# One barrier in place of two between the stages of a six-stage transformer block: the semaphores of a finished stage are cleared by GpSimd inside the next stage

## The chip, the cores and the metric

The kernel runs on one core of one Trainium2 chip. The metric is the device time of one execution in microseconds (us), the median over runs; lower is better. The engines are PE (TensorE), DVE (VectorE), ACT (ScalarE), POOL (GpSimd) and SP (SyncE, which here issues all DMAs).

## The reference

The input x has 2 x 512 tokens of 512 features. Six layers follow each other, each of them a layer norm, a function of it and a sum with x:

```python
x = x + 0.5 * _L0_ffn_ref(_layernorm(x), ...)    # ffn_a: dense 512x512 plus top-2 of 8 LoRA experts of rank 16
x = x + _L0_attn_ref(_layernorm(x), ...)         # alibi: 32 heads of 16, causal, a bias by position
x = x + 0.5 * _L0_ffn_ref(_layernorm(x), ...)    # ffn_c: as ffn_a
x = x + 0.5 * _L1_ffn_ref(_layernorm(x), ...)    # ffn_d: silu(x1) * x2 with 512 inner features
x = x + _L1_attn_ref(_layernorm(x), ...)         # wide: 32 heads of 128, causal
x = x + 0.5 * _L1_ffn_ref(_layernorm(x), ...)    # ffn_f: as ffn_d
```

All is float32. A product is made of three matmuls of a high and a low part (`product`, lines 57 to 59).

## The kernel before

The whole of x stays in SBUF (`core.x`, 8 tiles of 128 tokens), and so do its normalised transpose in two parts (`core.xt_hi`, `core.xt_lo`) and a small buffer for natural weights (`core.nat`). Each layer is a *stage*: one `nc.Block` with a program written by hand for each of the five engines. Nothing is scheduled by a tool; the order on an engine is the order of its program, and engines wait for each other on counting semaphores. `build` makes the stages one after the other.

A block ends with a barrier of all engines: each engine drains and reports, POOL collects the reports and releases all. Behind it stands `end_stage`: POOL clears the stage's semaphores by ranges of numbers (line 92; ahead of each range it drains itself), and a second barrier of all engines (line 93) follows, so that no engine begins the next stage before its semaphores read zero. The first barrier carries the line of the block's `nc.Block`: 401 (ffn_a and ffn_c), 1465 (alibi), 661 (ffn_d and ffn_f), 1064 (wide). Between six stages there are five such boundaries, called boundary 1 to 5 here:

1. ffn_a to alibi
2. alibi to ffn_c
3. ffn_c to ffn_d
4. ffn_d to wide
5. wide to ffn_f

The first weights of a stage are loaded ahead, in the stage before it (`load_ahead_sp`), and the norm of the first four tiles is also made there. The semaphores that both stages use are *kept*: they are not cleared with the stage that made them. So behind a boundary PE can begin at once with transposes of the weights loaded ahead (line 1898 in alibi, 282 in the ffn stages), or in wide ACT with their high part (line 1027). The other loads are issued by SP when the next block begins.

What POOL does first in a stage differs:

- alibi: it sets 33 columns of `slope` (lines 1624 and 1629) and copies the biases (1631). PE transposes both (lines 2016 and 2018) between its weight transposes and its first projection, `q` of heads 0 to 7.
- ffn_c: `pool.sem_inc(s_const, 2)` (line 422), then an iota (423). PE's program in `lora_stage` begins with `pe.wait_ge(s_const, 2)`, ahead of its first transpose.
- ffn_d, wide, ffn_f: `norm_rstd_pool`, whose first instruction (line 146) waits until DVE has the moments (`mv`) of the last four tiles.

The stage alibi works in 16 steps over groups of four heads, called *quads*: PE makes scores (line 1979), ACT their exponentials (1702), POOL masks them (1649), and small DMAs (line 1509) carry each quad's shift of the exponent into its operands ahead of its scores.

Of the kernel before, what the change touches and what calls it, by code (L numbers as in the profile page):

```python
# [61 lines left out]
class Core:  # L62


    def __init__(self, nc, ctx):
        self.nc = nc
        self.ctx = ctx
        self.sems, self.kept, self.stages = [], [], []
        self.nat = self.sbuf("nat", [P, 4, D])
        self.x = self.sbuf("x", [P, NT, D])  # L70
        self.xt_hi = self.sbuf("xt_hi", [P, KT, B * S], F32R)
        self.xt_lo = self.sbuf("xt_lo", [P, KT, B * S], F32R)
        self.ident = self.sbuf("ident", [P, P])

        self.stats, self.mv = self.sbuf("stats", [P, NT, 6]), self.sbuf("mv", [P, NT, 2])
        self.rstd, self.power = self.sbuf("rstd", [P, NT]), self.sbuf("power", [P, NT])
        self.psum = ctx.enter_context(nc.psum_tensor("psum", [P, 8 * BANK], F32))
# [11 lines left out]
        pass  # L89

    def end_stage(self):
        self.nc.clear_and_free_semaphores(self.sems)
        self.nc.all_engine_barrier()
        self.sems, self.kept = self.kept, []

    def bank(self, n, columns=BANK):
        return self.psum[:, n * BANK:n * BANK + columns]
# [45 lines left out]
def rstd_pool(pool, n, half):  # L143
    core, cols = n.core, slice(half * TB, half * TB + TB)
    pool.wait_ge(n.s_mv, TB * (half + 1))
    pool.tensor_scalar(core.rstd[:, cols], core.mv[:, cols, 1], EPS, None, ALU.add).then_inc(n.s_sum, 1)
    pool.wait_ge(n.s_sum, half + 1)
    pool.tensor_tensor(core.rstd[:, cols], core.rstd[:, cols], core.power[:, cols], ALU.pow).then_inc(n.s_rstd, 1)
# [26 lines left out]
def norm_rstd_pool(pool, n):  # L175
    if n.begun:
        rstd_pool(pool, n, 1)
        return
    pool.memset(n.core.power[:], -0.5).then_inc(n.s_power, 1)
    pool.wait_ge(n.s_power, 1)  # L180
    for half in range(B):
        rstd_pool(pool, n, half)
# [34 lines left out]
class Weights:  # L217
# [12 lines left out]
    def range(self):  # L230
        return range(len(self.parts))
# [115 lines left out]
def lora_stage(core, name, w_base, b_base, w_router, a_stack, b_stack, norm, following, load_following, x_in=None):  # L347
    nc = core.nc
    with ExitStack() as ctx:
# [51 lines left out]
        with nc.Block() as block:  # L401
            @block.sync
            def _(sp):
                if x_in is not None:
                    for t in range(0, NT, X_TILES):
                        sp.dma_start(core.x[:, t:t + X_TILES, :],
                                     x_in[t // TB].rearrange("(t p) c -> p t c", p=P)[:, t % TB:t % TB + X_TILES, :]
                                     ).then_inc(s_x[t // X_TILES], 16)
                weights_load_sp(sp, w)
                sp.wait_ge(w.s_t, len(DOWN_PARTS))  # L410
                load_ahead_sp(sp, load_following, following.s_nat)

            @block.gpsimd
            def _(pool):
                if x_in is not None:

                    pool.memset(core.ident[:], 0.0).then_inc(s_const, 1)
                    pool.wait_ge(s_const, 1)
                    pool.affine_select(out=core.ident[:], in_=core.ident[:], compare_op=ALU.not_equal, fill=1.0,
                                       base=0, pattern=[[-1, P]], channel_multiplier=1).then_inc(s_const, 1)  # L420
                else:
                    pool.sem_inc(s_const, 2)
                pool.iota(rank[:], pattern=[[0, TB], [-1, EXPERTS]], base=EXPERTS, channel_multiplier=0,
                          allow_small_or_imprecise_dtypes=True).then_inc(s_const, 1)
                norm_rstd_pool(pool, norm)

                pool.wait_ge(w.s_load[BIAS], 16)
                pool.tensor_scalar(half_bias[:], bias[:], 0.5, None, ALU.mult).then_inc(s_bias, 1)
                pool.wait_ge(s_bias, 1)
                for t in range(NT):  # L430
                    pool.wait_ge(norm.s_xn, t + 1)
                    pool.tensor_tensor(core.x[:, t, :], core.x[:, t, :], half_bias[:], ALU.add).then_inc(s_xb, 1)
                rstd_pool(pool, following, 0)
                pool.wait_ge(norm.s_t, NT)
                for t in FIRST_HALF:
                    xn_of(pool, following, t)
# [181 lines left out]
def swiglu_stage(core, name, w12, b12, w3, b3, norm, following, load_following, out=None):  # L618
    nc = core.nc
    with ExitStack() as ctx:  # L620
# [40 lines left out]
        with nc.Block() as block:  # L661
            @block.sync
            def _(sp):
                weights_load_sp(sp, w)
                if out is None:
                    sp.wait_ge(w.s_t, 4)
                    load_ahead_sp(sp, load_following, following.s_nat)
                if out is not None:
                    for t in range(NT):
                        sp.wait_ge(s_out, t + 1)  # L670
                        sp.dma_start(out[t // TB, (t % TB) * P:(t % TB + 1) * P, :], core.x[:, t, :]).then_inc(s_store, 16)
                    sp.wait_ge(s_store, 16 * NT)

            @block.gpsimd
            def _(pool):
                norm_rstd_pool(pool, norm)

                pool.wait_ge(w.s_load[B3], 16)
                pool.tensor_scalar(half_bias[:], bias[:], 0.5, None, ALU.mult).then_inc(s_bias, 1)
                pool.wait_ge(s_bias, 1)  # L680
                for t in range(NT):
                    pool.wait_ge(norm.s_xn, t + 1)
                    pool.tensor_tensor(core.x[:, t, :], core.x[:, t, :], half_bias[:], ALU.add).then_inc(s_xb, 1)
                if out is None:
                    rstd_pool(pool, following, 0)
                    pool.wait_ge(norm.s_t, NT)
                    for t in FIRST_HALF:
                        xn_of(pool, following, t)
# [277 lines left out]
def wide_stage_of_pairs(core, name, wq, wkv, wo, norm, following, load_following):  # L966
# [28 lines left out]
    with ExitStack() as ctx:  # L995
# [68 lines left out]
        with nc.Block() as block:  # L1064
            @block.sync
            def _(sp):
                for w in "vo":
                    load(sp, w, 0)
                for w in "qkv":
                    sp.wait_ge(s_wlo[w], 1)  # L1070
                    load(sp, w, 1)
                with sp.Fori(0, pairs - 2) as i:
                    for w in "oqkv":
                        ahead = 1 if w == "o" else 2
                        sp.wait_ge(s_wlo[w], i + ahead)
                        load(sp, w, i + ahead)
                sp.wait_ge(s_wlo["o"], pairs - 1)
                load(sp, "o", pairs - 1)
                for w in "qk":
                    sp.wait_ge(s_wlo[w], pairs)  # L1080
                load_ahead_sp(sp, load_following, following.s_nat)

            @block.gpsimd
            def _(pool):
                def pair(i):
                    for step in steps(i):
                        if step[0] == "load":
                            weights_lo(pool, step[1], i if step[1] == "o" else i + 1)

                norm_rstd_pool(pool, norm)  # L1090
                causal_mask_pool(pool, mask, s_mask, None)
                weights_lo(pool, "v", 0)
                run(pool, pair)
                rstd_pool(pool, following, 0)
# [314 lines left out]
def alibi_stage(core, name, w_qkv, b_qkv, w_out, b_out, norm, following, load_following):  # L1409
    nc = core.nc  # L1410
    scale = HD ** -0.5
    with ExitStack() as ctx:
# [52 lines left out]
        with nc.Block() as block:  # L1465
# [131 lines left out]

            @block.gpsimd
            def _(pool):
                def blocks_pool(pool):  # L1600

                    pool.memset(row_keys[:], FAR).then_inc(s_blocks, 1)
                    pool.memset(row_queries[:], 1.0).then_inc(s_blocks, 1)
                    done = 2
                    first = BLOCK * (BLOCKS - 1)
                    for tile, base, step, row, fill in (
                            (row_keys, first, 1, -BLOCK, 0.0), (row_queries, -first - 1, -1, BLOCK, 0.0),
                            (row_keys, -first + BLOCK - 1, -1, BLOCK, 0.0), (row_queries, -BLOCKS, 0, 1, 1.0),
                            (row_keys, SHIFT - 1, 0, -1, 1.0)):
                        pool.wait_ge(s_blocks, done)  # L1610
                        for strip in range(2):
                            rows = tile[64 * strip:64 * strip + 64, :]
                            pool.affine_select(out=rows, in_=rows, compare_op=ALU.is_ge, fill=fill, base=base,
                                               pattern=[[step, S]], channel_multiplier=row).then_inc(s_blocks, 1)
                        done += 2
                    pool.wait_ge(s_blocks, done)
# [498 lines left out]
```

## Time and profile before

| what | value |
|---|---|
| time, median of 3 runs | 1625.23 us (1624.03 to 1630.71) |
| the profiled execution's own time | 1631.95 us |
| its span, first to last instruction | 1630.1 us |
| mean granted TensorE clock in it | 0.976 of full |

The profile is of one execution, and rows below are in us from the start of its span unless marked ns. An instruction whose engine has a q behind its name (POOLq, SPq) is run by the engine's sequencer: drains, semaphore waits and updates, range clears. PEld is the weight load of PE.

### The profile page before, as it was taken

What the parts mean: (1) busy time and instruction counts of PE and PEld (TensorE: products, weight loads), DVE (VectorE), ACT (ScalarE), POOL (GpSimd) and SP (SyncE); (2) the same over time, 40 slices, a digit from 0 to 9 for tenths busy, and PEclk for the clock granted to TensorE, in tenths of its full rate; (3) what the DMA queues carried; (4) which work ended last, traced back from release to release, by engine and by line L of the source; (5) the groups of instructions that cost most, each with busy time, mean ns of one, the idle gap of its engine ahead of it and who ended that gap; (6) DMA issues with size and microseconds to landing.
All of it is one profiled execution on the core that took longest, in us unless ns stands there. A gap on an engine that the chain in (4) does not pass through costs nothing. (4 is left out here: it accounts for less than half of the span.)

```text
span 1630.1 us, 24977 instructions
## 1 busy us (share of the span) xinstructions
PE 1554.9 (95%) x8874; PEld 1266.6 (78%) x8874; DVE 937.3 (58%) x2435; ACT 647.8 (40%) x1297; POOL 329.3 (20%) x348
## 2 busy tenths in 40 slices
PE   7899997978988999999999999999999999999899
PEld 6675543566867888888888888888888888888777
DVE  6667776466345656556556565565565655655652
ACT  2235664322313434534434445344344453443331
POOL 3313443342221201202102012021020120210030
PEclk9999996889989999999999999999999999999999
DMA  3165664121101101101101011011010110110011
GB/s 110 53 167 155 189 195 138 66 66 52 33 16 50 52 14 39 51 0 51 39 13 51 13 39 51 0 51 39 13 51 13 39 51 0 51 39 1 1 59 52
DMA packets 79318, 88.13 MB, mean 54 GB/s; under 512 B 16328, under 2 KB 49360, under 8 KB 79264
## 3 DMA queue, kind: packets, MB, share of 16 engines
q1 hardware_dynamic: 79264, 87.42, 18.2%
q8 instruction: 32, 0.52, 0.1%
q14 instruction: 22, 0.18, 0.0%
HBM read 68.04 MB, written 19.23 MB: 54 GB/s over the span
## 5 line engine op out<-in xcount | busy, mean ns | idle before, releaser
L1031 POOL TENSOR_TENSOR wide_wo_lo<-wide_stage_o,wide_wo_hi 128x1024 fp32r<-128x1024 f32 x16 | 38.3, 2391 | 722.2 <-ACT wide_wo_hi L1027 722.2
L57 PE MATMUL psum<-wide_wv_hi,xt_hi 128*128 128x256 f32 x512 | 145.9, 285 | 1.4 <-DVE wide_v_lo L1160 1.4
L58 PE MATMUL psum<-wide_wv_lo,xt_hi 128*128 128x256 f32 x512 | 142.7, 279 | 0.0
L59 PE MATMUL psum<-wide_wv_hi,xt_lo 128*128 128x256 f32 x512 | 142.6, 279 | 0.0
L864 ACT ACTIVATE wide_probs<-wide_probs,wide_shift 128x128 f32<-128x128 f32 (+3 forms) x256 | 140.8, 552 | 4.2 <-DVE wide_shift L855 4.2
L905 ACT ACTIVATE wide_pt_hi<-psum 128x1280 fp32r<-128x1280 f32 x64 | 79.4, 1241 | 149.1 <-PE psum L898 149.1
L1792 DVE CUSTOM_DVE_ANT_0 alibi_scrap<-psum,alibi_mask 128x512 f32<-128x512 f32 (+3 forms) x256 | 111.3, 486 | 43.3 <-PE psum L1947 42.9
L1153 DVE TENSOR_TENSOR x<-psum,x 128x512 f32<-128x512 f32 x126 | 86.8, 689 | 46.1 <-PE psum L59 42.7
L851 DVE CUSTOM_DVE_ANT_0 wide_probs<-psum,wide_mask 128x128 f32<-128x128 f32 (+3 forms) x256 | 110.4, 488 | 0.0
L57 PE MATMUL psum<-xt_hi,wide_wq_hi 128*128 128x512 f32 x256 | 104.0, 406 | 6.5 <-DVE wide_wq_lo L1031 3.9
L1702 ACT ACTIVATE alibi_probs<-psum 128x1024 f32<-128x1024 f32 (+1 forms) x96 | 84.8, 883 | 61.7 <-PE psum L1979 61.4
L57 PE MATMUL psum<-wide_wo_hi,wide_o_hi 128*128 128x512 f32 x256 | 107.0, 418 | 1.7 <-DVE wide_o_lo L1160 1.7
L1160 DVE TENSOR_TENSOR wide_v_lo<-psum,wide_v_hi 128x256 fp32r<-128x256 f32 x128 | 54.2, 424 | 94.4 <-ACT wide_v_hi L1120 94.4
L876 DVE TENSOR_SCALAR wide_probs<-wide_probs,wide_inv 128x128 f32<-128x128 f32 (+3 forms) x256 | 104.8, 447 | 2.3
L58 PE MATMUL psum<-xt_lo,wide_wq_hi 128*128 128x512 f32 x256 | 102.6, 401 | 0.0
L59 PE MATMUL psum<-xt_hi,wide_wq_lo 128*128 128x512 f32 x256 | 102.4, 400 | 0.0
L58 PE MATMUL psum<-wide_wo_lo,wide_o_hi 128*128 128x512 f32 x256 | 101.8, 398 | 0.0
L59 PE MATMUL psum<-xt_hi,wide_wk_lo 128*128 128x512 f32 x256 | 101.1, 395 | 0.0
L57 PE MATMUL psum<-xt_hi,wide_wk_hi 128*128 128x512 f32 x256 | 101.0, 394 | 0.0
L58 PE MATMUL psum<-xt_lo,wide_wk_hi 128*128 128x512 f32 x256 | 101.0, 394 | 0.0
L59 PE MATMUL psum<-wide_wo_hi,wide_o_lo 128*128 128x512 f32 x256 | 100.5, 393 | 0.0
L1120 ACT ACTIVATE wide_v_hi<-psum 128x256 fp32r<-128x256 f32 x128 | 48.9, 383 | 127.2 <-PE psum L59 127.2
(337 smaller groups left out, 4013.2 us busy)
## 6 DMA issues: line engine op xcount, KB each, us to landing
nat<-L_attn_wq SPq DMA_DIRECT2D x32, 256.0 KB, 3.0
nat<-L_attn_wkv SPq DMA_DIRECT2D x16, 512.0 KB
wide_stage_v<-L_attn_wkv SPq DMA_DIRECT2D x16, 512.0 KB, 3.8
wide_stage_o<-L_attn_wo SPq DMA_DIRECT2D x16, 512.0 KB
alibi_ka<-alibi_k_rows SPq DMA_DIRECT2D x32, 200.0 KB
alibi_qa<-alibi_q_rows SPq DMA_DIRECT2D x32, 192.0 KB
alibi_q_rows<-alibi_q_hi SPq DMA_DIRECT2D x16, 256.0 KB, 3.1
alibi_k_rows<-alibi_k_hi SPq DMA_DIRECT2D x16, 256.0 KB, 3.1
```

What stands on the lines that cost most here:

```text
L57: pe.matmul(out, w_hi, x_hi, start=first, stop=False)
L58: pe.matmul(out, w_hi, x_lo, start=False, stop=False)
L59: return pe.matmul(out, w_lo, x_hi, start=False, stop=last)
L851: dve.tensor_tensor_reduce(out=un.probs[:, r, at], in0=un.scores()[:, at], in1=added[:, at], scale=1.0, scalar=LOW, op0=ALU.add, op1=ALU.m ...
L864: act.activation(un.probs[:, r, at], un.probs[:, r, at], ACT.Exp, bias=un.shift[:, r, qt:qt + 1], scale=un.scale, accum_out=un.sums[:, r, ...
L876: dve.tensor_scalar(un.probs[:, r, at], un.probs[:, r, at], un.inv[:, r, qt:qt + 1], None, ALU.mult).then_inc(un.s_probs, 1)
L905: act.activation(un.pt_hi[:, u % 2, :], un.probs_t(), ACT.Copy).then_inc(un.s_pt_hi, 1)
L1120: act.activation(hi, un.dense(slot(i, step))[:, 0:width], ACT.Copy).then_inc(un.s_dense_hi, 1)
L1153: dve.tensor_tensor(core.x[:, t, :], un.dense(slot(i, step)), core.x[:, t, :], ALU.add).then_inc(un.s_dense_free, 1)
L1160: dve.tensor_tensor(lo, un.dense(slot(i, step))[:, 0:width], hi.bitcast(F32), ALU.subtract).then_inc(un.s_dense_free, 1)
L1702: act.activation(probs[:, qd.probs_at(n, pair), :, slot * BANK:slot * BANK + width], core.psum[:, 4 * BANK:6 * BANK].rearrange("p (s c) -> ...
L1792: dve.tensor_tensor_reduce(out=qd.scrap[:, topped[0] % 2, 0:keys], in0=qd.natural_bank(step, strip)[:, at:at + keys], in1=qd.mask[:, S - k ...
```

## The change

`end_stage` no longer issues anything: it only lays the stage's semaphores aside in `retired`. At the start of the next stage's GpSimd program, behind the one barrier that is left, `clear_retired` clears and frees them. The second barrier is gone. A stage's semaphores are thus freed one stage later, so that those of the next stage get other numbers.

```diff
     def end_stage(self):
-        self.nc.clear_and_free_semaphores(self.sems)
-        self.nc.all_engine_barrier()
-        self.sems, self.kept = self.kept, []
+        self.retired, self.sems, self.kept = self.sems, self.kept, []
+
+    def clear_retired(self):
+
+        self.nc.clear_and_free_semaphores(self.retired)
+        self.retired = []
...
             @block.gpsimd
             def _(pool):
+                if core.retired:
+                    core.clear_retired()
                 if x_in is not None:
...
             def _(pool):
+                if core.retired:
+                    core.clear_retired()
                 norm_rstd_pool(pool, norm)
...
             def _(pool):
+                if core.retired:
+                    core.clear_retired()
                 def pair(i):
...
             def _(pool):
+                if core.retired:
+                    core.clear_retired()
+
                 def blocks_pool(pool):
```

The four places are the GpSimd programs of `lora_stage`, `swiglu_stage`, `wide_stage_of_pairs` and `alibi_stage`.

On POOL at boundary 1, before: the last tile of ffn_a's program, the branch out of the block, two range clears (shown as ISA) behind the first barrier, the branch into alibi's program behind the second barrier, and the slopes. The name in brackets is what the row waits for; drains and bare semaphore updates are not printed.

```order
L154 TENSOR_SCALAR ffn_a_xn<-x,mv,rstd 128x512 x3
L401 UNCONDITIONAL_BRANCH
L92 ISA [waits barrier_Pool_Activation_PE_DVE_SP_gather]
L92 ISA
L1598 UNCONDITIONAL_BRANCH [waits barrier_Pool_Activation_PE_DVE_SP_gather]
L1624 MEMSET alibi_slope 128x72
L1625 IOTA alibi_position 32x512
```

The same place in the changed kernel, whose lines are numbered from 3 to 12 higher:

```order
L157 TENSOR_SCALAR ffn_a_xn<-x,mv,rstd 128x512 x3
L404 UNCONDITIONAL_BRANCH
L1607 UNCONDITIONAL_BRANCH [waits barrier_Pool_Activation_PE_DVE_SP_gather]
L96 ISA x2
L1636 MEMSET alibi_slope 128x72
L1637 IOTA alibi_position 32x512
```

The two clears moved behind the branch into alibi's program, ahead of the slopes, and one of the two waits for the barrier is gone.

On POOL at boundary 2, before, from the last tile of alibi's program to the first rows of ffn_c's; the update of `s_const` stands unprinted between the branch of line 413 and the iota:

```order
L154 TENSOR_SCALAR alibi_k_lo<-x,mv,rstd 128x512
L1465 UNCONDITIONAL_BRANCH
L92 ISA [waits barrier_Pool_Activation_PE_DVE_SP_gather]
L92 ISA
L413 UNCONDITIONAL_BRANCH [waits barrier_Pool_Activation_PE_DVE_SP_gather]
L423 IOTA ffn_c_rank 128x32
```

And in the changed kernel:

```order
L157 TENSOR_SCALAR alibi_k_lo<-x,mv,rstd 128x512
L1474 UNCONDITIONAL_BRANCH
L416 UNCONDITIONAL_BRANCH [waits barrier_Pool_Activation_PE_DVE_SP_gather]
L96 ISA x2
L428 IOTA ffn_c_rank 128x32
```

Here the clears moved ahead of the update of `s_const`. At boundaries 3, 4 and 5 the clears (one, three and two of them, where there were two each) come to stand ahead of the instruction of `norm_rstd_pool`. On PE, DVE, ACT and SP the compute and DMA instructions stand in the same order as before.

## Rows read from the trace of the kernel before

**Rows 1.** Page, part 1: busy us (share of the span) x instructions.

```profile
PE 1554.9 (95%) x8874; PEld 1266.6 (78%) x8874; DVE 937.3 (58%) x2435; ACT 647.8 (40%) x1297; POOL 329.3 (20%) x348
```

**Rows 2.** Each block's barrier line, SP's release: count, duration ns min/median/max, first and last start.

```profile
L401 SPq EVENT_SEMAPHORE  x2: 17/17/17, 70.8 to 399.3; - x2
L1465 SPq EVENT_SEMAPHORE  x1: 17/17/17, 337.9 to 337.9; - x1
L661 SPq EVENT_SEMAPHORE  x2: 17/17/17, 484.7 to 1630.1; - x2
L1064 SPq EVENT_SEMAPHORE  x1: 17/17/17, 1550.6 to 1550.6; - x1
```

**Rows 3.** SP at the second barrier, line 93: whole run, then boundaries 2 to 4.

```profile
L93 SPq DRAIN  x5: 7/7/7, 70.9 to 1550.7; - x5
...
L93 SPq EVENT_SEMAPHORE  x5: 17/17/17, 71.6 to 1551.4; - x5
...
L93 SPq EVENT_SEMAPHORE  x1: 17/17/17, 338.9 to 338.9; - x1
...
L93 SPq EVENT_SEMAPHORE  x1: 17/17/17, 400.1 to 400.1; - x1
...
L93 SPq EVENT_SEMAPHORE  x1: 17/17/17, 485.5 to 485.5; - x1
```

**Rows 4.** Lines 92 and 93 at boundary 1 (70 to 72 us), POOL's sequencer.

```profile
L92 POOLq DRAIN  x2: 76/87/98, 70.8 to 71.1; - x2
L92 POOLq EVENT_SEMAPHORE_RANGE_CLEAR  x2: 95/146/196, 70.9 to 71.2; - x2
...
L93 POOLq DRAIN  x1: 45/45/45, 71.4 to 71.4; - x1
```

**Rows 5.** Timeline behind boundary 1: start, length, engine, line; idle before and releaser.

```profile
71.69 0.16 POOL L1624 MEMSET alibi_slope<- 128x72 f32 x1 [12.63 <-POOLq L93]
...
73.48 0.43 PE L2016 MATMUL psum<-ident,alibi_slope 128*72 128x128 f32 x1 [0.69 <-POOL alibi_slope L1629]
...
74.05 0.80 PE L57 MATMUL psum<-xt_hi,alibi_wq_hi 128*128 128x512 f32 x1
```

**Rows 6.** Boundary 2: line 93 on POOL, PE's wait by releaser, PE's timeline.

```profile
L93 POOLq DRAIN  x1: 40/40/40, 338.7 to 338.7; - x1
...
PEld psum L282 <- POOLq L422: 1.9, 1, 1.9
...
339.14 0.97 PE L282 MATMUL psum<-ident,nat 128*128 128x128 f32 x8 [1.48 <-PEq L93]
...
344.56 1.94 PE L282 MATMUL psum<-ident,ffn_c_base_nat 128*128 128x128 f32 x8 [1.66 <-DMA ffn_c_base_nat<-L_ffn_W_base]
...
349.65 1.94 PE L282 MATMUL psum<-ident,ffn_c_base_nat 128*128 128x128 f32 x8 [0.69 <-DVE ffn_c_base_lo L301]
```

**Rows 7.** POOL's first instruction behind boundaries 3, 4 and 5.

```profile
405.13 0.23 POOL L146 TENSOR_SCALAR rstd<-mv 128x4 f32<-128x4 f32 x1 [17.54 <-DVE mv L129]
...
491.33 0.23 POOL L146 TENSOR_SCALAR rstd<-mv 128x4 f32<-128x4 f32 x1 [12.42 <-DVE mv L129]
...
1558.18 0.23 POOL L146 TENSOR_SCALAR rstd<-mv 128x4 f32<-128x4 f32 x1 [13.54 <-DVE mv L129]
```

**Rows 8.** Windows: length, busy (x instructions) of PE, PEld, DVE, ACT, POOL; PEclk, DMA, GB/s.

```profile
74.05:76.82 2.77, 2.77 (x8) 2.20 (x8) 2.44 (x8) 0.85 (x3) 0.20 (x1) 0.50 0.99 366
76.82:80.77 3.95, 3.95 (x18) 3.17 (x17) 2.76 (x4) 0.69 (x1) 3.66 (x7) 1.00 0.90 240
193.34:203.73 10.39, 10.39 (x82) 5.53 (x82) 8.13 (x36) 7.12 (x10) 4.42 (x10) 1.00 0.72 204
...
275.70:289.22 13.52, 12.46 (x69) 5.74 (x70) 7.97 (x35) 7.09 (x11) 4.41 (x10) 0.50 0.20 62
488.04:493.24 5.20, 5.19 (x12) 4.10 (x13) 3.69 (x9) 1.06 (x1) 1.83 (x5) 0.50 1.09 347
```

**Rows 9.** Timeline, PE's longest wait in alibi.

```profile
262.18 0.80 PE L1979 MATMUL psum<-alibi_qa,alibi_ka 58*128 58x512 f32 x2 [5.12 <-DMA alibi_qa<-alibi_shift]
```

More of the change, by code:

```diff
@@ L67, in __init__ @@
         self.ctx = ctx
-        self.sems, self.kept, self.stages = [], [], []
+        self.sems, self.kept, self.retired, self.stages = [], [], [], []
         self.nat = self.sbuf("nat", [P, 4, D])
```

## The prediction

> **What bounds the kernel now.** I began with the page's busy shares: PE is busy 95% of the span [rows 1], so time is won where PE stands still, and the boundaries are such places. The page counts no barrier as work of an engine, so next I read the instructions of the barrier lines. The first barrier's release reaches SP at 70.8, 337.9, 399.3, 484.7 and 1550.6 us [rows 2] (the 1630.1 in those rows is the end of the last block), the second one's at 71.6, 338.9, 400.1, 485.5 and 1551.4 us [rows 3]. The reader is to see five stretches of 0.8, 1.0, 0.8, 0.8 and 0.8 us in which four engines only wait for POOL's clears: 4.2 us together, 0.26% of the time. That is all that the change can take away directly. What is left of it depends on who waits for POOL when the next stage begins, which the timelines behind the boundaries show.
>
> **What is removed: the second barrier.** In the stretch of boundary 1 POOL runs two drains of 87 ns on average, two clears of 146 ns on average and a drain of 45 ns [rows 4], and SP's release takes 17 ns [rows 3]: 0.53 us of bars in a stretch of 0.8 us. The rest is the way between the instructions. I price the barrier by the distance between the two releases, not by its bars. The Trainium skill, "Perfetto Trace Analysis", section on the sequencer-only instruction, says that a drain's bar is only its execution and that the wait before it and the propagation of its update are not in the profile; by the bars alone, taken for all boundaries alike, boundaries 3 to 5 would give 1.6 us in place of 2.4, and the time would come out 0.8 us higher. The trace agrees with that rule: 0.53 of 0.8 us is in bars.
>
> **What is moved: the clears.** POOL does the same drains and clears (in other numbers of ranges), now as the first work of the next stage. At boundary 1 this work reaches from the release at 70.8 to 71.4 us, where the drain of the second barrier starts [rows 4]: 0.6 us that POOL begins its stage later than the other engines do.
>
> *Boundary 1.* Here PE waits for POOL. PE could start its weight transposes 0.8 us earlier, but its transpose of the slopes waits 0.69 us for POOL's columns and starts at 73.48; the first projection follows at 74.05 [rows 5]. POOL's first slope instruction starts at 71.69 [rows 5]. In the changed kernel it follows the clears, which end at about 71.4 [rows 4]; with 0.0 to 0.1 us for the step to it, it starts 0.2 to 0.3 us earlier than now, and so do the slopes, their transpose and the projection. I take 0.25 us. PE's wait for the slopes grows from 0.69 to about 1.25 us: this is where the stall of the second barrier goes. Bounds: 0.8 if POOL's columns turn out not to decide, and a loss of 0.3 if the clears take twice as long amid other engines' updates (0.6 us more, of which 0.3 are already won). No row shows a clear beside running engines, so neither is excluded; I take the value that the rows of clears in quiet give.
>
> *Boundary 2.* PE's first wait in ffn_c is the `s_const` that POOL raises; the waits put 1.9 us of PEld down to that line 422, and PE starts at 339.14 [rows 6]. In the changed kernel POOL raises it where the second barrier's drain now starts, at 338.7 [rows 6]; PE followed the second release (338.9) by 0.2 us, so it starts at about 338.8 to 338.9: a gain of 0.24 to 0.4, and I take 0.35 us, the update being visible a little sooner than a release. The bounds are again a loss of 0.3 and the full 1.0. SP issues the base weights 1.0 us earlier, so PE's wait for them, 1.66 us at 344.56, shrinks to about 1.0; but at 349.65 PE waits for DVE [rows 6], whose work hangs on PE's first transposes. What the DMA gives is given back there, and 0.35 us stay.
>
> *Boundaries 3, 4 and 5.* POOL's first instruction there starts at 405.13, 491.33 and 1558.18 us, after waits of 17.54, 12.42 and 13.54 us for DVE's moments [rows 7], that is 5.0, 5.8 and 6.8 us behind the second release. Clears of 0.6 us for two ranges (an estimate of 0.9 for three) lie wholly under this wait; without this cover they would cost what they cost at boundary 1. The weights that PE or ACT needs first are already on the chip, and SP's loads are issued as much earlier as everything else. So the whole stage moves forward by the full stretch: 3 x 0.8 = 2.4 us. Bounds: 0 (if what the engines ran into at the second release they now run into anyway) and 2.4. I take 2.4, since SP is already at the second barrier's drain 0.1 us behind the first release, at 70.9 of 70.8 and at 1550.7 of 1550.6 [rows 2, 3]: the engines go on at once.
>
> *At no cost.* Freeing the semaphores a stage later changes only their numbers. One of the five clears falls from two ranges to one, one rises to three; both lie under the waits of [rows 7].
>
> **Sum.** 0.25 + 0.35 + 2.4 = 3.0 us. The profiled execution took 1631.95 us, 1.85 us more than its span, and nothing outside the span changes: it would become 1628.95 us. That execution is 6.7 us above the median of the runs shown, 1625.23. I take the 3.0 us off that median: **1622.2 us**, 0.18% less.
>
> **Rivals.**
>
> *POOL does not decide at boundaries 1 and 2.* Then all 4.2 us are gained: 1621.0 us. Against it stand the two waits of PE that name POOL [rows 5, 6].
>
> *The change gives nothing.* The barrier that is left, or the first work behind it, takes the time that the other lost, for instance because updates of the other engines are held while POOL clears. Gain 0: 1625.2 us. For it speaks that no row shows clears beside running engines; against it, that SP goes on within 0.1 us of a release [rows 2, 3].
>
> *The granted clock rises behind the boundaries.* Behind boundary 1 PE has the clock at 0.50 (1.2 GHz of 2.4) for the first 2.77 us of its projection, behind boundary 4 for 5.20 us with 12 matmuls, against 18 matmuls in 3.95 us at 1.00 [rows 8]; each time PE had stood still before. With shorter standstills the clock may stay up. Half of 2.77 + 5.20 is 4.0 us: 1618.2 us. At boundary 1 PE does not stand still for less time in all, since its wait for the slopes grows. The Trainium skill, "TensorE: Matmul & The Clock Gate", Part 1, says that idleness lowers the clock, that sustained work raises it, and that the chip's watching runs on its own and does not restart with the kernel; by that rule where a drop falls would differ from run to run. The one execution before cannot tell this apart.
>
> *Slower: more quads of alibi at half clock.* In the profiled execution PE waits 5.12 us in alibi for a shift's DMA, until 262.18 [rows 9]. Behind it quads take 13.52 us at a clock of 0.50; one from 193.34 to 203.73 took 10.39 at 1.00 (windows from a quad's first scores to the next quad's) [rows 8]. So each quad that falls to half clock costs 3.1 us. The change moves SP's loads in alibi forward by 0.8 us and PE's work by only 0.25, so this chain of small DMAs meets PE in another phase. One more such quad cancels the 3.0 us (1625.3 us); with four more, 12.4 us, the kernel is slower than any no-change reading allows, 1634.6 us. From the second quad on it ends above the time before. The spread of the three runs before, 6.7 us, is as large as two such quads. It can go the other way too: one such quad fewer than now gives 1619.1 us.
>
> **How the numbers follow.** Forecast 0.55; all 4.2 us 0.10; nothing 0.10; clock up 0.10; alibi's quads 0.15, of which 0.10 more of them at half clock and 0.05 fewer. The likeliest gives 1622.2 us, by itself 1621 to 1625 with the bounds above. The range that holds 8 in 10 reaches down past the clock rival to 1617 us and up past two more slow quads, 1628.4, to 1629 us. About 0.5%, 8.1 us, is what a measurement of this kernel can tell from no change: faster means below 1617.1, slower above 1633.4. Below 1617.1 comes only the clock rival together with a quad, or two fewer quads: 0.07. Above 1633.4 needs four quads: 0.05. The rest, 0.88, is within 0.5%.
>
> **What would show it.** Right: one barrier line per boundary; behind boundaries 3, 4 and 5 the first PE or ACT work starts 0.1 us behind the release, as it now does behind the second; behind boundary 1 PE's wait for the slopes is about 1.25 us; behind boundary 2 PE's first transpose waits for POOL and starts about 0.9 us behind the release (now 339.14 - 337.9 = 1.24, second barrier included); the clears stand in POOL's program with the lengths of before. Wrong: clears at boundary 1 clearly longer than 146 ns on average, a first instruction that starts late on an engine that waits for nothing named, or stage lengths that differ by more than 1 us in places with no boundary, above all in alibi's last quads.

## The result and the profile after

| | kernel before | kernel after |
|---|---|---|
| median of 12 runs, us | 1627.24 (1619.13 to 1631.58) | 1619.91 (1613.88 to 1625.44) |
| ratio of after to before, 95% interval | | 0.9957 (0.9937 to 0.9977) |
| profiled execution, us | 1631.95 | 1620.08 |
| its span, us | 1630.1 | 1618.4 |

The time lies in the range of the prediction, and the difference is under 0.5%. But the two medians are 7.3 us apart where 3.0 were forecast, and the interval leaves out the ratio that 3.0 us would give, 0.9982. Two more sets of runs gave 0.9986 (0.9959 to 1.0014) and 0.9962 (0.9923 to 1.0002). (A ratio on record is not the quotient of the two medians beside it, here 0.9955.) So two questions remain: whether the sum of the prediction stands in the trace, and where the rest comes from.

The page, part 1, of the kernel after; the counts are those of [rows 1], and POOL lost none of its instructions:

```profile
PE 1542.7 (95%) x8874; PEld 1260.9 (78%) x8874; DVE 941.3 (58%) x2435; ACT 647.6 (40%) x1297; POOL 328.2 (20%) x348
```

SP's releases in the kernel after, by the blocks' lines (ffn_a and ffn_c share one, ffn_d and ffn_f another), then the clears, which now are line 96:

```profile
L404 SPq EVENT_SEMAPHORE  x2: 17/17/17, 68.6 to 388.4; - x2
...
L1474 SPq EVENT_SEMAPHORE  x1: 17/17/17, 325.2 to 325.2; - x1
...
L666 SPq EVENT_SEMAPHORE  x2: 17/17/17, 472.0 to 1618.3; - x2
...
L1071 SPq EVENT_SEMAPHORE  x1: 17/17/17, 1539.6 to 1539.6; - x1
...
L96 POOLq DRAIN  x10: 49/80/127, 68.7 to 1539.9; - x10
L96 POOLq EVENT_SEMAPHORE_RANGE_CLEAR  x10: 45/112/352, 68.8 to 1540.0; - x10
```

There is one release per boundary where [rows 2, 3] have two. At boundary 1 the clears have the lengths of [rows 4], 93 and 196 ns: running beside the other engines they are no longer than in quiet, so that bound of the forecast (a loss of 0.3 us) falls away.

Boundary 1, timeline of the kernel after (start, length, engine, line; idle before and releaser), beside [rows 5]:

```profile
69.29 0.16 POOL L1636 MEMSET alibi_slope<- 128x72 f32 x1 [12.37 <-POOLq L404]
...
71.08 0.30 PE L2028 MATMUL psum<-ident,alibi_slope 128*72 128x128 f32 x1 [1.26 <-POOL alibi_slope L1641]
...
71.57 0.50 PE L57 MATMUL psum<-xt_hi,alibi_wq_hi 128*128 128x512 f32 x1
```

POOL starts 0.66 us behind the (first) release in place of 0.91, and PE's transpose of the slopes stands 2.45 us behind it in place of 2.70: 0.25 us gained, and PE's wait for POOL has grown from 0.69 to 1.26 us. Boundary 2, beside [rows 6]:

```profile
326.03 1.00 PE L285 MATMUL psum<-ident,nat 128*128 128x128 f32 x8 [1.04 <-POOLq L96]
...
331.81 1.94 PE L285 MATMUL psum<-ident,ffn_c_base_nat 128*128 128x128 f32 x8 [1.99 <-DMA ffn_c_base_nat<-L_ffn_W_base]
...
336.57 1.72 PE L285 MATMUL psum<-ident,ffn_c_base_nat 128*128 128x128 f32 x7 [0.36 <-DVE ffn_c_base_lo L304]
```

PE names POOL's clears as what it waits for, and starts 0.83 us behind the release (at full resolution; before 1.28 behind the first release): 0.45 us gained. The trace of the kernel after has no instruction of its own for the update of `s_const`. The second clear carries it: it ends 0.78 us behind the release, and PE follows by 0.05. The second set of base transposes is 11.37 us behind it, before 11.79: 0.42 us of that is still there. Boundaries 3, 4 and 5, first work of PE or ACT, and then POOL's first instruction:

```profile
388.47 1.28 PE L285 MATMUL psum<-ident,nat 128*128 128x128 f32 x10 [0.51 <-PEq L404]
...
472.08 1.06 ACT L1034 ACTIVATE wide_wq_hi<-nat 128x1024 fp32r<-128x1024 f32 x1 [2.45 <-PEq L666]
...
1539.70 1.50 PE L285 MATMUL psum<-ident,nat 128*128 128x128 f32 x12 [0.45 <-PEq L1071]
```

```profile
393.35 0.23 POOL L149 TENSOR_SCALAR rstd<-mv 128x4 f32<-128x4 f32 x1 [16.72 <-DVE mv L132]
...
477.83 0.23 POOL L149 TENSOR_SCALAR rstd<-mv 128x4 f32<-128x4 f32 x1 [10.72 <-DVE mv L132]
...
1546.36 0.23 POOL L149 TENSOR_SCALAR rstd<-mv 128x4 f32<-128x4 f32 x1 [12.73 <-DVE mv L132]
```

The first work follows the release by 0.1 us. POOL still waits for DVE's moments (compare [rows 7]), so the clears are under that wait, and the full stretch is won: 0.82, 0.81 and 0.80 us. ffn_f, which has little half clock in it, shows that this stays to the end: from first release to last release it took 79.47 us before and 78.7 us now. Call *head* of a stage the time from the (first) release to the first work that counts: PE's transpose of the slopes at boundary 1, the first work of PE or ACT at the others. The five heads together: 0.25 + 0.45 + 2.43 = 3.1 us. Outside the span there are 0.2 us less too: time less span is 1.93 us in the mean over 99 runs of the kernel before and 1.71 over 36 of the kernel after.

The profiled pair differs by 11.9 us. Most of that has no boundary in it. Windows of 45 us in alibi (length, busy and instructions of PE, PEld, DVE, ACT, POOL; PEclk, DMA share, GB/s), first before, then after:

```profile
255.00:300.00 45.00, 37.70 (x226) 17.48 (x227) 21.45 (x87) 21.16 (x31) 14.75 (x29) 0.62 0.30 90
```

```profile
255.00:300.00 45.00, 37.91 (x270) 18.33 (x271) 21.53 (x74) 26.51 (x37) 14.68 (x33) 0.89 0.27 87
```

PE is busy for the same 38 us, but with the clock at 0.62 on average it gets 226 matmuls done, and at 0.89, 270. Yet PE's wait for the shift's DMA that leads into it is there in both, 5.12 us [rows 9] and now

```profile
257.05 0.79 PE L1991 MATMUL psum<-alibi_qa,alibi_ka 58*128 58x512 f32 x2 [5.72 <-DMA alibi_qa<-alibi_shift]
```

How long the clock stays down after it differs from execution to execution of one kernel: alibi took 256.6, 266.0 and 256.5 us in three profiles of the kernel after, and 267.1 and 256.3 in two of the kernel before.

### The profile page after: what moved, and what is told of

It reads as the page before. It is cut to its first block and busy times, and to the rows that moved or that the text cites. A ratio compares the mean times of both kernels' runs of the same rounds, so it can differ in the third digit from the quotient of the medians.

```text
span 1618.4 us, 24921 instructions
## 1 busy us (share of the span) xinstructions
PE 1542.7 (95%) x8874; PEld 1260.9 (78%) x8874; DVE 941.3 (58%) x2435; ACT 647.6 (40%) x1297; POOL 328.2 (20%) x348
```

## Experiments

Three theories. **A**: the heads of the stages give 3.1 us, the rest of a difference between medians is the chance of stretches at half clock. **B**: boundary 1 does more than its head, since alibi's chain of DMAs meets PE in another phase. **C**: the change keeps the clock up, because PE stands still less at the boundaries. An error after ± is one standard error of a mean.

**Four kernels on one chip.** First the kernel before, unchanged:

> The kernel before, unchanged, so that each of its runs shows its granted clock. Theory A (only the heads of the stages moved, 3.1 us in all, and the rest of the 7.3 us between the medians is where half-clock stretches happened to fall): ratio 1.000, and run times follow the mean granted clock, about 0.3 to 0.4 us less for each us less at half clock. Theory B (boundary 1 changes how alibi's last quads meet their DMAs) and theory C (shorter standstills behind boundaries 2 to 5 keep the clock up): the same ratio, but the mean clock of these runs lies clearly below that of the changed kernel's runs, 0.975 against 0.980.

Measured: median 1627.11 us, ratio to the other runs of the same kernel 1.0024 (1.0005 to 1.0044). One kernel against itself came out with an interval that leaves out 1.0. (The quotient of the two medians is 1.0006.) So an effect of 0.2% is not told by one set of 12 runs, and this holds for the first result too. Second, the kernel after, unchanged:

> The changed kernel, unchanged. Theory A: 0.9981 (3.1 us less), and at an equal mean clock its runs lie 3 us below those of the kernel before. Theories B and C: 0.9955 (7.3 us less) again, most of it with a higher mean clock.

Measured: 1624.34 us, 0.9986 (0.9959 to 1.0014), only 1.7 us under the 1626.06 of the kernel before. Third and fourth, the change at boundary 1 alone and, with `MERGED = (2, 3, 4, 5)`, at the four others alone:

```diff
+MERGED = (1,)
...
     def end_stage(self):
-        self.retired, self.sems, self.kept = self.sems, self.kept, []
+        self.boundary = getattr(self, "boundary", 0) + 1
+        if self.boundary in MERGED:
+            self.retired, self.sems, self.kept = self.sems, self.kept, []
+        else:
+            self.nc.clear_and_free_semaphores(self.sems)
+            self.nc.all_engine_barrier()
+            self.sems, self.kept = self.kept, []
```

> One barrier at boundary 1 alone, two at the others. Theory A: 0.25 us less, ratio 0.9998; behind boundary 1 GpSimd's first instruction starts 0.66 us behind the release, at the other boundaries the second release follows the first by 0.8 to 1.0 us. Theory B: 4 to 5 us less, ratio 0.997, with alibi (release to release) about 4 us shorter than in the kernel before. Theory C: 0.25 us less.

> One barrier at boundaries 2 to 5, two at boundary 1. Theory A: 2.9 us less, ratio 0.9982. Theory B: 2.9 us less. Theory C: about 7 us less, ratio 0.9957, with fewer us at half clock behind boundaries 2 and 4 than the 10 and 7 of the kernel before.

Measured: boundary 1 alone 1623.41 us, 0.9987 (0.9962 to 1.0011); the others alone 1620.80 us, 0.999 (0.9969 to 1.001). By the ratios both could be anything from 2 us slower to 6 us faster. The second barrier on SP, in the kernel with boundary 1 alone, then in the other:

```profile
L100 SPq EVENT_SEMAPHORE  x4: 17/17/17, 330.9 to 1546.0; - x4
```

```profile
L100 SPq EVENT_SEMAPHORE  x1: 17/17/17, 69.1 to 69.1; - x1
```

In the first, the second release is 1.01, 0.66, 1.18 and 0.64 us behind the first at boundaries 2 to 5, where 0.8 to 1.0 were expected; at boundaries 3 and 5 it clears one range in place of two.

The heads answer what the medians can't. Boundary 1 alone has POOL's first instruction 0.66 us behind the release there, as the kernel after; the other kernel has 0.90, as the kernel before, and at boundary 2 PE at 0.83, at boundaries 3 and 5 at 0.12. Each boundary acts by itself. Each run lists its mean granted clock, and time follows it: over 195 runs of the six kernels with no barriers added, a straight line with one slope gives 10.2 ± 0.5 us per 0.01 of clock, and the scatter of a kernel's runs falls from between 3.5 and 5.8 us to 2.9. At the same clock the kernel after is 3.5 ± 0.6 us under the kernel before, boundary 1 alone 0.8 ± 0.9, the others alone 4.8 ± 0.9. The 3.5 of the kernel after agrees with A's 3.1 and the 0.2 us outside the span; the two parts add up to 5.5 ± 1.3. But laying time against clock takes out whatever the change itself does to the clock, so this can't test C, and B only so far as it does not act by half clock. In plain means boundary 1 alone is 2.6 ± 1.4 us under the kernel before and the others alone 3.9 ± 1.5. Alibi took 259.9 us with boundary 1 changed alone and 254.6 with the others changed alone, where profiles of one kernel differ by 10 us. So B's 4 us are not seen, and not excluded either.

**The clears behind the work that PE waits for.** What is left at boundaries 1 and 2 is POOL's clears ahead of slopes and constants.

```diff
             def _(pool):
-                if core.retired:
-                    core.clear_retired()
...
                 pool.iota(rank[:], pattern=[[0, TB], [-1, EXPERTS]], base=EXPERTS, channel_multiplier=0,
                           allow_small_or_imprecise_dtypes=True).then_inc(s_const, 1)
+                if core.retired:
+                    core.clear_retired()
                 norm_rstd_pool(pool, norm)
...
                                  bias_rows[:, 0, :].rearrange("r (h c) -> r c h", c=HD)).then_inc(s_bias_turn, 1)
+                if core.retired:
+                    core.clear_retired()
                 norm_rstd_pool(pool, norm)
```

> The kernel after with the clears of boundaries 1 and 2 moved behind the work of GpSimd that TensorE waits for: at boundary 1 behind slopes, positions and bias copy (GpSimd then waits 2.27 us for the statistics anyway), at boundary 2 behind the signal of the constants and the iota. Theory A (only the heads of the stages moved, the rest of what medians show is the chance of stretches at half clock): GpSimd's first memset at boundary 1 at 0.1 us behind the release in place of 0.66, TensorE's wait for the slopes 0.7 us in place of 1.26; at boundary 2 TensorE's first transpose 0.15 us behind the release in place of 0.83; sum 1.2 us more than the kernel after, so 4.3 us under the kernel before (about 1621.5 beside 1626), ratio 0.997. Theory B (boundary 1 does more than its head, since alibi's start sets how later transfers meet): time would fall or rise by several us more than that. Rival at boundary 1: the clears merely move into the wait for the statistics and delay the norm: then the first rstd of GpSimd stands later than 5.0 us behind the release and nothing is gained there.

Measured: 1617.33 us, 0.9966 (0.9934 to 0.9997). Its timeline behind boundaries 1 and 2, whose releases are at 69.68 and 322.85 us, and then at the second set of base transposes:

```profile
69.76 0.16 POOL L1633 MEMSET alibi_slope<- 128x72 f32 x1 [11.79 <-POOLq L404]
...
71.55 0.30 PE L2027 MATMUL psum<-ident,alibi_slope 128*72 128x128 f32 x1 [0.69 <-POOL alibi_slope L1638]
...
323.11 0.97 PE L285 MATMUL psum<-ident,nat 128*128 128x128 f32 x8 [0.47 <-PEq L1474]
...
333.62 1.23 PE L285 MATMUL psum<-ident,ffn_c_base_nat 128*128 128x128 f32 x8 [0.49 <-DVE ffn_c_base_lo L304]
```

POOL starts at 0.08, PE waits 0.69 us for the slopes, and at boundary 2 PE starts at 0.27 (0.15 was expected). The second set of base transposes is 10.77 us behind the release where the kernel after has 11.37: 0.6 us, kept. The heads give 0.58 + 0.56 = 1.1 us more than the kernel after, and so 4.3 in all. The rival of POOL's own wait doesn't come true: POOL's first `rstd` behind boundary 1 starts 5.0 us behind the release in both.

**The same, and PE kept busy at boundary 4.**

```diff
+                for _ in range(10):
+                    pe.matmul(core.bank(5), core.xt_hi[:, 0, 0:P], core.xt_hi[:, 0, 0:S], start=True, stop=True)
```

> As the run before, and 10 more matmuls of 128x128 by 128x512 at the start of TensorE's program of the wide stage (boundary 4), whose results nothing uses: they lie in TensorE's wait for the first weights there. If the half clock behind that boundary comes of TensorE's idle time there, the stretch at half clock behind it (3.4 to 6.8 us in the traces so far) goes, and with 0.5 us given back per us at half clock the time falls by 1.7 to 3.4 us against the run without them. Theory that such a stretch has another cause or that the matmuls only delay the first real one: same or up to 2 us slower.

Measured: 1619.16 us, 0.9959 (0.993 to 0.9988), no faster than without. Windows behind boundary 4, first without these matmuls, then with them:

```profile
469.90:481.00 11.10, 8.25 (x32) 6.50 (x32) 8.46 (x15) 4.85 (x7) 5.09 (x11) 0.85 0.64 190
481.00:495.00 14.00, 9.49 (x49) 7.69 (x50) 7.46 (x22) 6.23 (x14) 2.01 (x1) 1.00 0.14 39
```

```profile
470.10:481.00 10.90, 9.23 (x42) 7.07 (x42) 8.26 (x15) 5.35 (x7) 4.88 (x11) 1.00 0.65 193
481.00:495.00 14.00, 10.90 (x41) 9.00 (x42) 5.94 (x19) 5.26 (x12) 2.19 (x1) 0.76 0.14 39
```

With these matmuls the clock stays at 1.00 behind the boundary, and falls 12 us behind the release, where PE has gaps of its own. But the profile of the kernel after, without any matmuls added, has the same: PEclk is 1.00 from 472 to 483 us, behind its release at 471.98, and 0.76 from 483 to 497. So this profile doesn't tell what the matmuls did to the clock. The 1.7 to 3.4 us that were expected of them didn't come.

**One bare barrier more.**

```diff
     def end_stage(self):
+        self.nc.all_engine_barrier()
         self.retired, self.sems, self.kept = self.sems, self.kept, []
```

> The kernel after with one more barrier, without clears, at the end of each stage. It splits what the pair of barriers cost into the barrier and the clears. If the clears were most of it (clear 92 to 352 ns, drain 49 to 127 ns by the kernel after, barrier the rest): second release 0.25 to 0.4 us behind the first at each boundary, in place of 0.80 to 1.01 in the kernel before, and the same at all five. If the barriers are the dear part: 0.6 us or more.

Measured (one run, so that only the heads count): the block's release at boundary 1 is at 69.276 us, the second at 69.608, and PE follows it by 0.12:

```profile
69.73 0.52 PE L1911 MATMUL psum<-ident,nat 128*128 128x128 f32 x3 [0.83 <-PEq L92]
```

It is 0.33 us at boundaries 1, 2, 3 and 5, and 0.65 at boundary 4, for which the trace gives no reason. So of the 0.8 us of a stretch before, 0.33 was the barrier and 0.5 the clears. On SP such a barrier is bars of 7 and 17 ns; the rest of the 0.33 is in no bar of SP.

**POOL delayed behind the clears.**

```diff
     def clear_retired(self):
 
         self.nc.clear_and_free_semaphores(self.retired)
         self.retired = []
+        for n in range(4):
+            self.nc.gpsimd.memset(self.idle[:, n, :], 0.0)
```

> The kernel after with 4 memsets of 128x128 on GpSimd behind the clears of each boundary, about 0.2 us each, 0.8 us in all. It asks where GpSimd's time behind a release lies on the path. Theory A: at boundary 1 TensorE's wait for the slopes grows by 0.8 us (1.26 to about 2.1), at boundary 2 TensorE's first transpose slips from 0.83 to about 1.6 us behind the release, and at boundaries 3 to 5 nothing moves (first work still 0.1 us behind the release, GpSimd's wait for the statistics shorter by 0.8 us). Rival: GpSimd's start matters at boundaries 3 to 5 too: then the first work or the first norm there slips by 0.8 us.

Measured (one run): POOL's four memsets, PE's wait for the slopes at boundary 1, and POOL's update and PE's start at boundary 2, whose release is at 326.10:

```profile
L100 POOL MEMSET idle<- x20: 205/206/209, 70.1 to 1542.1; 128x128 f32 x20
```

```profile
72.45 0.43 PE L2031 MATMUL psum<-ident,alibi_slope 128*72 128x128 f32 x1 [1.84 <-POOL alibi_slope L1644]
```

```profile
L430 POOLq EVENT_SEMAPHORE  x1: 17/17/17, 327.0 to 327.0; - x1
...
327.08 0.66 PE L288 MATMUL psum<-ident,nat 128*128 128x128 f32 x4 [1.19 <-POOLq L430]
```

The memsets overlap and start every 0.145 us, so the delay is 0.58 us and not 0.8. By that much PE's wait for the slopes grows (1.26 to 1.84): boundary 1 is as theory A has it. At boundaries 3 to 5 nothing moves: first work 0.12, 0.10 and 0.12 us behind the release. At boundary 2 the expectation failed: PE starts at 0.98 in place of 0.83, not 1.6. POOL's `sem_inc` there is an instruction of the sequencer. It ran at 327.01, 0.07 us after the first memset began (326.95), while the last began at 327.38. In the kernel after, where the clear carries the update, PE starts 0.15 us sooner. The Trainium skill, "PSUM — Partial Sum Buffer", section on engine and sequencer instructions, says that a sequencer waits for earlier instructions to be dispatched, not completed; the trace agrees, with 0.07 us here.

**Repeats, and a dose that the scatter can't hide.** The kernel after a third time, the kernel after with six bare barriers more in `end_stage`, and the late clears again, on one chip:

> The kernel after, a third set of runs beside the kernel before on one chip. Theory A (the heads give 3.1 us, the rest is the chance of stretches at half clock): medians 1 to 6 us under the kernel before, and 2.8 us once time is laid against the granted clock of each run. Theory C (the change itself keeps the clock up): the granted clock is higher than that of the kernel before by 0.002 or more, as in the first set (0.9798 against 0.9766 and 0.9764), and the median 5 us or more under.

> The kernel after with six more barriers, without clears, at the end of each stage: 0.33 us each by the run with one, so 2.0 us at each of five boundaries, 10 us in all, in which no engine works. A dose large enough to be seen above the scatter of runs: what does one us of standing still between stages cost in the median? Theory A: one us for one, 10 us over the kernel after (about 1632), granted clock as without. Theory C (idle time at the boundaries also takes the clock down): granted clock lower by 0.002 to 0.006 and 2 to 6 us more than 10. Rival that the barriers overlap with transfers under way and are partly hidden: under 8 us.

> The kernel with the late clears again, beside the kernel after on one chip. Theory A: 1.1 us under the kernel after at the same clock (0.55 at boundary 1, 0.56 at boundary 2 by the heads of its first profile), 4.2 under the kernel before. Rival that what is given at the two heads is taken back by the next wait: same as the kernel after within 0.5 us.

Measured beside 1624.36 us of the kernel before: after 1619.90, 0.9962 (0.9923 to 1.0002), with a mean granted clock of 0.9765 where the kernel before had 0.9766, so not raised; six barriers 1634.45, 1.0035 (1.0001 to 1.0069); late clears 1617.59, 0.9933 (0.9897 to 0.9968).

For the late clears theory A expected 1.1 us less than the kernel after at the same clock. That was not seen: over their 24 runs they are 3.4 ± 0.7 us under the kernel before at the same clock, and the kernel after 3.5 ± 0.6, so the difference is -0.2 ± 0.8 us. The rival, that later waits take the gain of the heads back, is excluded only up to the second set of base transposes, where 0.6 us are still there.

The six barriers moved the first work of PE (ACT and PE alike at boundary 4) by 2.0, 2.3, 2.0, 2.3 and 2.1 us, 10.7 together. In the mean the kernel is 13.7 ± 1.5 us slower than all 36 runs of the kernel after: about 1.3 us for one. Its granted clock is lower as well, 0.9717 ± 0.0008 where the kernel after has 0.9779 ± 0.0007. This is about what theory C expected, and A, with the clock as without, missed it. At the same clock only 7.3 ± 1.0 us are left, less than the 10.7 that stand at the heads: so a comparison at the same clock can hide a part of a true loss or gain. Its profile shows one of the ways. Behind boundary 5, first the kernel after in its third set, then with six barriers: PE's transposes, and a window of 1.5 us over them:

```profile
1542.72 1.50 PE L285 MATMUL psum<-ident,nat 128*128 128x128 f32 x12 [0.43 <-PEq L1071]
```

```profile
1542.65:1544.15 1.50, 1.43 (x13) 1.46 (x14) 0.13 (x1) 0.76 (x2) 0.00 (x0) 1.00 0.24 57
```

```profile
1553.18 2.15 PE L287 MATMUL psum<-ident,nat 128*128 128x128 f32 x9 [2.50 <-PEq L93]
```

```profile
1553.10:1554.60 1.50, 1.42 (x7) 1.45 (x8) 0.00 (x0) 0.30 (x1) 0.00 (x0) 0.50 0.34 55
```

After 2.50 us in which PE stood still the clock is at 0.50 (1.2 GHz) and 1.5 us hold 7 matmuls; after 0.43 us it is at 1.00 and they hold 13. The Trainium skill, "TensorE: Matmul & The Clock Gate", Part 1, has idleness lower the clock, and this pair agrees. It doesn't happen each time: behind boundary 3 of the same execution PE stood still for 2.79 us, and the clock stays at 1.00 over the 1.5 us that follow:

```profile
397.67:399.17 1.50, 1.50 (x14) 1.50 (x15) 0.20 (x1) 0.83 (x2) 0.00 (x0) 1.00 0.29 52
```

So C's mechanism exists at a dose of 2 us. That it acts at the 0.8 us of this change isn't shown.

## Why the prediction came out as it did

**The change by parts.** The sum was right in its mechanism: POOL decides at boundaries 1 and 2, the full stretch is won at 3 to 5, 3.1 us by the heads where 3.0 were predicted. Boundary 1 came out at the 0.25 us taken, with PE's wait at 1.26 us for the 1.25 predicted, boundaries 3 to 5 at 2.43 for 2.4.

**Steps that missed.** *Boundary 2* was 0.45 us (0.42 some 11 us later) where 0.35 were taken; the starts that the prediction names, 338.8 to 338.9, give 0.24 to 0.34. It expected the update of `s_const` as an instruction behind the clears, and PE 0.1 to 0.2 us behind that; the clear carries the update, and PE follows its end by 0.05. *The base weights there*: "PE's wait for them, 1.66 us at 344.56, shrinks to about 1.0" failed; the profile after has 1.99. (The wait differs between executions: a second profile of the kernel before has 0.45 us, two more of the kernel after 0.31 and 0.24.) SP does issue the load 1.0 us earlier (0.08 us behind the first release, before 1.09), but PE's transposes that wait for it start 6.6 us behind the release where it was 6.7 (6.2 and 6.1 in the two others): the load took longer. The next step held, that PE then waits for DVE and what the DMA gives or takes does not count: that start is 11.79 us behind the release in both profiles of the kernel before and 11.37 in all three of the kernel after. *"Nothing outside the span changes"* was wrong by 0.2 us.

**The rivals.** That POOL doesn't decide is refuted by the delayed POOL: PE's wait at boundary 1 grew by all of the delay. That nothing is won is refuted by the heads, and the clears beside running engines were as short as in quiet. That the clock rises: neither shown nor excluded for this change. Behind boundary 1 the profile after has no half clock, but the two later profiles of that kernel have it again, as both of the kernel before have. The granted clock was higher in the first set (0.9798; the kernel before had 0.9766 in its next 12 runs), equal in the third, and 0.9779 ± 0.0007 to 0.9767 ± 0.0005 over all runs. Slower by alibi's quads: the chance is real, alibi alone differs by 10 us between profiles of one kernel, but it strikes both kernels.

**The size.** Over all sets the means are 1626.7 ± 0.5 us (111 runs) and 1622.0 ± 0.9 (36 runs), 4.7 ± 1.0 apart; 3.1 of it stands at the heads and 0.2 outside the span. The first set's 7.3 us were this and a favourable draw. That the mean of 1622.0 meets the forecast 1622.2 is partly luck: the forecast took its 3.0 us off a median of 3 runs, 1625.23, which lies 1.5 us under the mean of the 111. Whether the 1.4 ± 1.0 us left are chance, or what the clock gives for the shorter standstills (by 1.3 us for one, 3.1 would become 4.0), stays open.

**The faster version.** With the clears behind POOL's first work the mean over 24 runs is 1619.4 ± 1.1 us: 7.3 ± 1.2 under the kernel before and 2.5 ± 1.4 under the kernel after. By the heads it is 4.3 and 1.1. At the same clock it is 3.4 us under the kernel before and level with the kernel after, so its lead over the latter goes with its granted clock, 0.9805 ± 0.0011 where the kernel after has 0.9779 ± 0.0007, two standard errors apart. Alibi took 253.2 and 253.4 us in its two profiles with 17.1 us at half clock each, less than in any profile of the kernel before or after, and 17.1 us again in the one with the added matmuls. But these profiles are of executions with a clock of 0.983 to 0.987, and its other runs go down to 0.970. That the earlier slopes raise the clock was not tried.

## What to carry to other kernels

Price a barrier by the distance between the two releases and by the first work behind each, boundary by boundary; housekeeping that moves behind a barrier is free only where its engine waits for something later, and where others wait for that engine's first work it belongs behind that work, by the heads here. A gain of 3 us in 1625 is read from the heads of the stages, where two profiles agree to 0.1 us, and not from two medians of 12 runs: a kernel against itself gave 1.0024. What the heads can't tell is whether a change also moves the clock; six barriers, 10.7 us by the heads, cost 13.7 ± 1.5.

## What the runs showed of the hardware

- A clear of a range of semaphores took 45 to 352 ns in the kernel after, and no longer beside running engines than in quiet. A bare barrier of all engines took 0.33 us from release to release, most of it in no bar of SP; of the 30 added in the run with six at each boundary two took 0.66 and 0.68.
- An increment that stands by itself on POOL's queue ran 0.07 us after the first of four memsets ahead of it had begun, and before the other three began.
- PE stood still for 2.50 and 2.79 us at two boundaries of one execution; the clock was at half behind the first and full behind the second.
- Time follows the granted clock, 10 us per 0.01, and stretches at half clock come and go between executions of one kernel: 23.9 and 51.2 us of them in alibi alone in two profiles of the kernel before.
